# Second attention stage: the keys copied out of their bank once, and masked per head by GpSimd

### What does this kernel compute?

```python
nl = _ln(x[:B2], n1l_g, n1l_b)
ns = _ln(x[B2:], n1s_g, n1s_b)
# in _attn_branch, hd = 16, 12 heads
qkv = (xp @ w_qkv).reshape(B2, N, 3, H, hd).transpose(2, 0, 3, 1, 4)
a = jax.nn.softmax(jnp.einsum('bhnd,bhmd->bhnm', q, k) * scale, axis=-1)
o = jnp.einsum('bhnm,bhmd->bhnd', a, v).transpose(0, 2, 1, 3).reshape(B2, N, C)
o = o @ w_proj + b_proj
```

### Which lines change?

In the stage with `prenorm`, for groups 1 to 7, ScalarE copies bank 1 once into `keys_flat` in SBUF, and GpSimd makes `keys_a` from it with four `tensor_tensor` operations of two heads each, one in step 1, two in step 2 and one in step 3. The value projection waits for the copy instead of the masked keys. The third attention stage keeps ScalarE's masks, and group 0 keeps VectorE's.

```diff
+            keys_flat = sb("keys_flat", [P, WIDE])
...
+            def mask_keys_a(g, h):
+                pool.wait_ge(S["keys_copied"], g)
+                if g >= 2:
+                    pool.wait_ge(S["scores_done"], per_group * (g - 1))
+                out = keys_a[g % 2][:, h:h + 2, :]
+                nc.gpsimd.tensor_tensor(out, keys_flat[:, :].rearrange("p (a n) -> p a n", a=1)
+                                        .to_broadcast([P, 2, WIDE]),
+                                        head_mask[:, h:h + 2].rearrange("p (h a) -> p h a", a=1)
+                                        .to_broadcast([P, 2, WIDE]), ALU.mult).then_inc(S["keys_a_made"], 2)
...
                 if prenorm and j == 1 and g + 2 < groups:
                     pre_pow(g + 2)
+                if prenorm and g + 1 < groups:
+                    for h in ((), (0,), (2, 4), (6,))[j]:
+                        mask_keys_a(g + 1, h)
...
             def values(g, n):
-                if n == 0:
+                if n == 0 and prenorm and g >= 1:
+                    pe.wait_ge(S["keys_copied"], g)
+                elif n == 0:
                     pe.wait_ge(S["keys_a_made"], 8 * g + 8)
...
+            def copy_keys(g):
+                act.wait_ge(S["qk_done"], 3 * g + 2)
+                act.wait_ge(S["keys_a_made"], 8 * g)
+                nc.scalar.activation(keys_flat[:, :], bank(1)[:, 0:WIDE], ACT.Copy).then_inc(S["keys_copied"], 1)
...
                     elif j == 1:
                         copy_q(g, 0)
+                        if prenorm:
+                            copy_keys(g)
...
-                if g < groups and j == 1:
+                if g < groups and j == 1 and not prenorm:
                     mask_keys_a(g, range(4))
-                if g < groups and j == 2:
+                if g < groups and j == 2 and not prenorm:
                     mask_keys_a(g, range(4, 8))
```

### What does the profiler show before the change?

How to read it: one execution, slowest core, us unless ns; L and a number is a source line. 1 busy time by engine, 2 the same in 40 slices (tenths; PEclk the granted TensorE clock), 3 DMA queues, 4 the chain that set the end, 5 groups by cost and what they waited for, 6 DMA issues and landing times. The chain is left out here.

```text
span 1008.3 us, 20827 instructions
## 1 busy us (share of the span) xinstructions
PE 864.5 (86%) x7565; PEld 756.6 (75%) x7565; DVE 543.4 (54%) x1462; ACT 457.9 (45%) x1120; POOL 408.4 (40%) x454
## 2 busy tenths in 40 slices
PE   6978999999994798984889997878877899999985
PEld 5977988888983576764889985666656898778775
DVE  2124555455564787865562324777764622555563
ACT  1235555555541476762334434675734211444431
POOL 3633444344453232222341224766671174334361
PEclk9989999999997799995899996999987999999998
DMA  9901111111110011110000052532200022232251
GB/s 283 309 2 53 27 33 33 30 35 23 28 33 1 9 20 16 14 19 1 1 1 1 1 172 55 122 66 40 59 10 1 16 79 79 60 86 83 76 172 52
DMA packets 96323, 55.51 MB, mean 55 GB/s; under 512 B 61568, under 2 KB 86512, under 8 KB 96224
## 3 DMA queue, kind: packets, MB, share of 16 engines
q1 hardware_dynamic: 90304, 42.00, 17.2%
q0 software_dynamic: 3792, 7.84, 2.2%
q10 hardware_dynamic: 2128, 4.34, 1.5%
HBM read 29.61 MB, written 13.92 MB: 43 GB/s over the span
## 5 line engine op out<-in xcount | busy, mean ns | idle before, releaser
L688 POOL TENSOR_TENSOR attn_prob<-attn_prob,attn_recip 100x432 f32<-100x432 f32 x64 | 58.3, 911 | 105.6 <-DVE attn_recip L1048 105.6
L237 POOL TENSOR_TENSOR attn_prob_x<-attn_prob,attn_recip 100x864 f32<-100x864 f32 x32 | 52.6, 1643 | 72.2 <-DVE attn_recip L519 72.2
L1503 POOL DMA_INDIRECT results<-moe_hid_shared x43 | 41.1, 955 | 75.0 <-ACT moe_hid_shared L1724 75.0
L1266 ACT ACTIVATE mlp_hid<-psum,columns 128x384 f32<-128x384 f32 x72 | 39.9, 581 | 57.6 <-PE psum L78 39.7
L1043 DVE TENSOR_REDUCE attn_row_sum<-attn_prob 100x12 f32<-100x432 f32 x64 | 38.4, 600 | 45.9 <-ACT attn_prob L915 45.8
L815 PEld LDWEIGHTS psum<-attn_prob_t,attn_values 108*64 108x64 f32 x1024 | 36.9, 142 | 32.8 <-issue 13.1
L815 PE MATMUL psum<-attn_prob_t,attn_values 108*64 108x36 f32 x1024 | 43.9, 233 | 18.6 <-ACT attn_prob_t L922 7.6
L915 ACT ACTIVATE attn_prob<-attn_prob 100x432 f32<-100x432 f32 x64 | 36.6, 572 | 27.1 <-POOL attn_prob L695 24.5
L2106 PE MATMUL psum<-embed_w_tok,embed_patches 128*128 128x192 f32 x216 | 39.2, 343 | 10.1 <-DMA embed_w_tok<-in_tok_w 6.0
L788 PE MATMUL psum<-attn_keys_a,attn_q_a 128*64 128x288 f32 x256 | 47.2, 445 | 0.0
L1172 POOL TENSOR_TENSOR mlp_rstd<-mlp_var_eps,neg_half 128x1 f32<-128x1 f32 x18 | 10.6, 588 | 88.9 <-DVE mlp_var_eps L1321 88.9
(11 more groups left out here) (390 smaller groups left out, 2829.4 us busy)
## 6 DMA issues: line engine op xcount, KB each, us to landing
embed_patches<-in_x SPq DMA_DIRECT2D x18, 384.0 KB, 23.8
sorted_rows<-mlp_pad_rows SPq DMA_DIRECT2D x1, 4214.0 KB, 16.8
moe_hid_shared<-sorted_rows SPq DMA_DIRECT2D x43, 98.0 KB, 2.0
attn_v<-attn_v_tok SPq DMA_DIRECT2D x16, 216.0 KB
attn_values<-attn_v_tok SPq DMA_DIRECT2D x96, 27.0 KB
raw_a<-in_w_gu_dram SPq DMA_DIRECT2D x8, 288.0 KB, 3.2
raw_b<-in_w_gu_dram SPq DMA_DIRECT2D x16, 144.0 KB, 3.3
h_rows<-results SPq DMA_DIRECT2D x6, 288.0 KB, 5.4
```

The lines of the kernel that those rows point to most:

```text
L237: nc.gpsimd.tensor_tensor(prob_x[k % 2][:, :, :, :], prob[k % 3][:, :, :].rearrange("p h (a n) -> p h a n", a=1) .to_broadcast([QP, HEADS, ...
L688: nc.gpsimd.tensor_tensor(pr, pr, recip[k % 2][:, :].rearrange("p (h a) -> p h a", a=1) .to_broadcast([QP, HEADS, SEQ]), ALU.mult).then_in ...
L1266: nc.scalar.activation(hid[(n // chunks) % 2][:, c, :], bank(n % 3)[:, 0:MW], ACT.Gelu, bias=b_up[:, c:c + 1]).then_inc(S["gelu_done"], 1)
L1503: nc.gpsimd.indirect_dma_start(out=results, out_offset=bass.IndirectOffsetOnAxis(ap=x_in[j % x_ring][:, D:D + 1].bitcast(U32), axis=0), in ...
```

### How long did it take before?

| | us |
|---|---|
| median of 3 runs | 1012.08 (1010.62 to 1013.5) |
| the profiled execution | 1010.49, span 1008.3 |
| TensorE busy | 864.5 (86%) |
| VectorE / ScalarE / GpSimd busy | 543.4 / 457.9 / 408.4 |
| second attention stage, 350 to 364 us: TensorE, VectorE, ScalarE, GpSimd busy | 13.22, 11.33, 10.53, 4.34 of 14.00 |

### What happened to the run time?

Change in run time: +1.4%.

| | runs | median, us | range, us |
|---|---|---|---|
| kernel before | 4 | 1012.16 | 1010.62 to 1013.5 |
| changed kernel | 4 | 1025.09 | 1018.2 to 1030.12 |
| changed kernel, measured again beside an experiment | 7 | 1021.3 | 1020.42 to 1024.63 |
| kernel before, in that second call | 16 | 1010.74 | 1005.85 to 1017.51 |

The ratio to the kernel before is 1.0144 (95% interval 1.0095 to 1.0193), and 1.0101 (1.007 to 1.0131) in the second measurement. The change makes the kernel slower by 10 to 13 us, where 1011 us with a range of 1006 to 1017 was forecast. Ratios and intervals are of fast executions: two of the ten with nine filler matmuls, 1026.1 and 1028.6 us, were slow and are left out of its ratio.

What follows compares the result with a forecast made beforehand. TensorE bounds the stage, its gaps closing at other engines' handovers. Group terms +0.4 - 5 x 0.1 - 0.7 - 0.5 sum to about -1.3 us, giving 1011 us, 8 times in 10 between 1006 and 1017 us.

Steps and rivals of the forecast that it cites:

- The GpSimd operations: Four masks per group on GpSimd, 1.16 us each, 4.6 us per group, fitting into its 73.5 us of idle time.
- the order on GpSimd: In each group the last mask runs behind the second normalisation, and the next group's scores wait for that mask.
- The relief of ScalarE: Taking 56 mask operations off ScalarE gives back some 20 us, none of it on the end by itself.
- six GpSimd operations in a row: From power operation to last mask in the three-tile group, GpSimd runs 7.3 us, ending at 382.2, handovers near 382.5.
- its case for 1016 us: Handovers or shared memory access stretch six GpSimd steps by 0.1 us each, 0.6 us in each of seven groups.
- a loss of 0.4 us: In the group with three statistics tiles, the next scores come about 0.4 us later than their 382.07 before.
- come out even or ahead: The five two-tile groups have their power operation about 0.45 us earlier and end even or 0.2 us ahead.

Runs made afterwards that it cites:

- nine filler matmuls: Changed kernel plus nine identity transposes on TensorE before the wait of the first scores in groups 1 to 6: 1022.73 us, ratio 1.0071.

### Why was the prediction wrong?

**The GpSimd operations cost what was forecast.** The change gives GpSimd four masks per group; a mask of 128x576 was estimated at 1.16 us from two other sizes and took 1.147. The copy on ScalarE that replaces its masks took 0.41 us, and the order on GpSimd, with the last mask behind a normalisation of the probabilities and the next group's scores behind that mask, was read rightly from the code.

**The relief of ScalarE was read rightly in direction.** VectorE's row sums waited 6.6 us for ScalarE's exponentials in the stage, where they had waited 17.3. With GpSimd's masks cut to 16 columns for six of the seven groups the kernel took 1006.7 us against 1011.0 before (ratio 0.9972, 0.9942 to 1.0002), so the relief looks worth some 4 us, not clear of noise.

**The step that failed: six GpSimd operations in a row, 7.3 us without a gap.** The prediction ran power, mask, normalisation, two masks, normalisation and last mask one behind the other. The second normalisation in fact stood idle 1.26 to 1.94 us for VectorE's row sums, 9.4 us in six groups. These stood behind the x_hat operations, which make the normalised input of the group after next. x_hat took 0.67 us for two tiles before, and 1.28 to 2.08 us once GpSimd's masks ran beside it; all thirteen tiles together rose from 4.3 to 10.2 us. The prediction priced shared memory access only as 0.1 us on each of GpSimd's own steps, in its case for 1016 us; GpSimd's masks did not grow, and VectorE's x_hat did. That the normalisation waits for VectorE could be seen in the kernel before: in the group that the prediction read it started 6.60 us after the power operation, after 3.73 us of idle time. The prediction put it at 5.23 us and did not say what would bring the row sums forward; in the change it came after 6.98.

The times of the groups agree. Means of the six groups that have a power operation, read from the timelines of one execution each, us:

| | kernel before | the change | x_hat moved | other work in x_hat's place |
|---|---|---|---|---|
| power operation to second normalisation | 6.86 | 6.48 | 4.98 | 5.55 |
| power operation to the next scores | 7.12 | 8.60 | 7.10 | 7.66 |

With x_hat out of the way the chain of six operations did run as forecast, and the scores came as late as in the kernel before. With x_hat held, the interval grew by 1.5 us per group, 8.9 us in six. The forecast for the group that it read, the one with three tiles, was a loss of 0.4 us; it lost 1.9.

**That this is the main cause is shown by one moved line.** With x_hat made in step 3 of a group's four steps instead of step 2, and everything else of the change in place, the kernel took 1006.2 us (0.9956 of the kernel before, 0.9917 to 0.9994), against 1025.1 and 1021.3 us for the change as it was. With work of nearly the same length (two statistics operations, 0.62 us) put in x_hat's old place it took 1014.4 us, and that work was not held. That is 3.4 us above the kernel before (ratio 1.001, 0.9979 to 1.0042), where the change lost 10.6 and 12.9 us. So 7 to 10 us of the change's cost come from the hold, and the step from 1006 to 1014 us, about 8 us, from there being any work in that place. Placing the last mask directly behind the others gave 1014.6 us: the loss needs both the late normalisation and the mask behind it. Both edits together gave 1002.8 us. Whether moving x_hat would also speed up the kernel before was not tried.

**What held x_hat.** x_hat, a `tensor_scalar` that reads and writes SBUF, started at 432.91 us beside two masks of 432.33 to 434.59 us and took 2.08 us for two tiles, its first tile 1.79:

```profile
432.33 2.26 POOL L705 TENSOR_TENSOR attn_keys_a<-attn_keys_flat,head_mask 128x576 f32<-128x576 f32 x2
432.91 2.08 DVE L1011 TENSOR_SCALAR attn_x_hat<-h_rows,attn_pre_mv,attn_pre_rstd 128x192 f32<-128x192 f32 x2
```

The masks of the other four heads' keys, which VectorE makes from PSUM, kept their 1.36 us beside GpSimd's operations, and the statistics, which read SBUF, their 0.62. GpSimd's masks never grew: 1.145 to 1.152 us in all 28. "SBUF — State Buffer" of the Trainium skill, in the section on who interferes with whom, states that VectorE and GpSimd share a pair of SBUF ports, that a `tensor_scalar` can take VectorE's two-port mode, and that whoever issues first has the pair for its whole instruction. The traces agree that the `tensor_scalar` was held by a mask that had begun before it. They show more than one instruction's hold: the first tile waited through the rest of one mask and through the next.

**The interval of one group stood for all.** The prediction took 7.2 us from the power operation to the next scores, from the group with three tiles, and let the five with two tiles come out even or ahead. In these five the kernel before had 6.46 to 8.05 us (7.11 in the mean), so the single reading was near the mean by luck; the changed kernel had 8.26 to 8.66 in them. Where the kernel before had its shortest, 6.46 us (360.07 to 366.53), the change has 8.65 (362.66 to 371.31): of these 2.2 us, 1.65 are the idle time before the second normalisation, and the rest is that GpSimd's work alone is longer than the old interval.

**A cost was missing: TensorE's clock.** In the six groups TensorE stood 13.2 us before the first scores (2.11, 2.48, 1.34, 1.76, 2.28 and 3.21 us). Behind two of the waits, at 353 and 438 us, the granted clock fell to the lower of its two levels, 1.2 GHz: 0.55 over 353 to 360 us and 0.62 over 436 to 445 us, where the stage before the change ran at 1.00 from 350 to 450 us:

```profile
353.00:360.00 7.00, 6.92 (x47) 0.55 0.30 30
436.00:445.00 9.00, 6.65 (x44) 0.62 0.25 25
```

The four score matmuls behind such a wait took 1.23 us instead of 0.71. With eighteen useless transposes in front of each wait the clock stayed at 1.00 from 350 to 450 us and the kernel took 1015.2 us, against 1021.3 us for the change on the same chip, whose clock over that stretch was 0.90. That is 6.1 of the 10.6 us lost there. In the two profiled executions 4.4 us of it stand in the stage, whose length fell from 103.3 to 99.0 us (91.9 in the kernel before); the rest lies outside it, and what brings it is open. So the clock is part of what the late scores cost, 4 to 6 us, and the larger part of the longer stage is the late scores themselves. The clock also bears on the scatter: four runs of the change took 1018.2 us at a mean clock of 0.942 and 1024.6 to 1030.1 us at 0.924 to 0.933. "TensorE: Matmul & The Clock Gate" of the Trainium skill, in its part on the clock gate, has the default state as the throttled one that activity releases; the run with eighteen transposes agrees.

The two ways of cutting the loss overlap and do not add up: an earlier last mask shortens the waits, and short waits leave the clock up more often (0.97 over 350 to 450 us with the last mask moved, 0.93 and 0.90 for the change).

### What carries over to other kernels?

Before work goes to GpSimd because it is idle, list what VectorE runs at the same time, and ask of each `tensor_scalar` within SBUF whether anything waits behind it; here moving one such operation to another step turned 1021 to 1025 us into 1006. A forecast that adds up one engine's queue needs every input of that queue checked, not only the queue's own durations, and more than one period of the loop read. A new wait on TensorE is to be priced with the slower clock that may follow it, not with its own length alone: here that was 4 to 6 of 10.6 us.

### What was not expected of the hardware?

- The hold lasted beyond one instruction: of masks that ran back to back, x_hat was held through two of them (1.94 us for one tile, where 0.37 is usual, in the group of three tiles) and through three when three were put in a row (3.18 us for two tiles, beside 3.35 us of masks).
- The same wait did not always cost the clock: it fell behind waits of 2.11 and 3.21 us and not behind one of 2.48 us in the same execution (the scores behind it took 0.71 us). In another execution of the change it fell four times, once within 4 us of a wait of 1.75 us.
- Eighteen transposes that nobody reads, 2.2 us of work in each of six groups, made the kernel 6.1 us faster.
